# Attention over a long context: the weighted sum of values turned round, in fp32 and four column groups

### What is the reference?

```python
def reference(x, ctx_1024, ...):
    # x: (1, 128, 256), ctx_1024: (1, 12544, 256), all fp32, 16 heads of 16
    x = x + xattn(layernorm(x), ctx_1024, ctx_1024, Wq, Wk, Wv, Wo, bo)
    x = x + attn(layernorm(x), W1, b1, W2, b2)     # causal, 128 tokens, no softmax
    x = x + ffn(layernorm(x), wg, w1, w2)          # 8 experts, the best one per token
    return x

def xattn(xq, xk, xv, Wq, Wk, Wv, Wo, bo):
    q, k, v = proj(xq, Wq), proj(xk, Wk), proj(xv, Wv)
    dot = scaling * jnp.einsum('bmhf,bnhf->bhmn', q, k)
    attn = jax.nn.softmax(dot, axis=-1)
    out = jnp.einsum('bhmn,bnhf->bmhf', attn, v)
    return jnp.einsum('bmhf,ehf->bme', out, Wo_hf) + bo
```

### What was edited?

The values are kept in fp32 with a column of ones (17 columns per head) and become the stationary operand. The exponentials, in fp32, become the moving operand, 128 columns per head. The four heads of a group of four go to four groups of 32 columns of the array, so their results lie in rows 0, 32, 64 and 96 of one PSUM bank. The splits of exponentials and values are gone with the tiles that held them. The rounding of the keys moves from ScalarE to VectorE, and so does the copy of the values. The keys of chunk c+4 are now made after the third and fourth scores of chunk c and the values of chunk c+2 after the first and second; the stacking DMAs wait for the rounded keys alone. After the stream the sum, which lies transposed, is copied to SBUF and transposed back by four TensorE transposes before the division.

```diff
-VP = 3
-VC = VP * HD + 1
-VS = VC + 1
+VC = HD + 1
+CG = 32
...
-        weights_lo = [ssb(f"weights_lo{i}", [P, HH * T], FP16) for i in range(4)]
...
-        v_st = [ssb(f"v_st{i}", [P, KEYT, H, VS], BF16) for i in range(RING)]
-        v_rest = ssb("v_rest", [P, KEYT * D])
+        v_st = [ssb(f"v_st{i}", [P, KEYT, H, VC]) for i in range(RING)]
...
-            if c.has(k - 2 * GC):
-
-
-                sp.wait_ge(s("weights"), Q4 * c.n(k - 2 * GC + 1))
-            else:
-                sp.wait_ge(s("k_hi"), c.n(k + 1))
+            sp.wait_ge(s("k_hi"), c.n(k + 1))
...
-        def pool_values(pool, s, c, k):
-
-            b = c.ring(k)
-            rest = v_rest[:, :].rearrange("p (t h d) -> p t h d", t=KEYT, h=H)
-            pool.wait_ge(s("v_rest"), c.n(k + 1))
-            nc.gpsimd.tensor_tensor(v_st[b][:, :, :, HD:2 * HD], rest,
-                                    zero[:, :].unsqueeze(2).unsqueeze(3).to_broadcast([P, KEYT, H, HD]),
-                                    ALU.add).then_inc(s("v_mid"), 1)
-            pool.wait_ge(s("v_mid"), c.n(k + 1))
-            nc.gpsimd.tensor_tensor(v_st[b][:, :, :, 2 * HD:3 * HD], rest, v_st[b][:, :, :, HD:2 * HD],
-                                    ALU.subtract).then_inc(s("v_ready"), 1)
...
-            pe.wait_ge(s("weights_lo"), Q4 * c.n(0) + (i + 1))
+            pe.wait_ge(s("weights"), Q4 * c.n(0) + (i + 1))
             if i == 0:
                 pe.wait_ge(s("v_ready"), c.n(1))
-            hi = hi_view(weights_f[i][:, :])
             for h in range(HH):
-                for w in (hi, weights_lo[i][:, :]):
-                    mm = nc.tensor.matmul(o_ps[half][:, h * VS:h * VS + VC], w[:, h * T:(h + 1) * T],
-                                          v_st[b][:, t, half * HH + h, 0:VC], start=False, stop=False,
-                                          skip_group_check=True)
+                row, col = divmod(half * HH + h, Q4)[::-1]
+                mm = nc.tensor.matmul(o_ps[0][CG * row:CG * row + VC, col * T:(col + 1) * T],
+                                      v_st[b][:, t, half * HH + h, :], weights_f[i][:, h * T:(h + 1) * T],
+                                      start=False, stop=False, skip_group_check=True)
             mm.then_inc(s("weighted"), 1)
...
-                    if i < 2 and c.has(AHEAD):
-                        pe_keys(pe, s, c, AHEAD, i)
-                    if i >= 2 and c.has(2):
-                        pe_values(pe, s, c, 2, i - 2)
+                    if i < 2 and c.has(2):
+                        pe_values(pe, s, c, 2, i)
+
+                    if i >= 2 and c.has(AHEAD):
+                        pe_keys(pe, s, c, AHEAD, i - 2)
...
-        def act_values(act, s, c, k):
-            b = c.ring(k)
-            act.wait_ge(s("values"), c.n(k + 1))
-            if c.has(k - RING):
-                act.wait_ge(s("weighted"), Q4 * c.n(k - RING + 1))
-            nc.scalar.activation(v_st[b][:, :, :, 0:HD], v_ps3.rearrange("p t (h d) -> p t h d", h=H),
-                                 ACT.Copy).then_inc(s("v_hi"), 1)
...
         def dve_keys(dve, s, c, k):
             b = c.group(k)
+            dve.wait_ge(s("keys"), c.n(k + 1))
+            if c.refills(k):
+                dve.wait_ge(s(f"stack{b}"), 16 * NDMA * (c.fills(k) - 1))
+            nc.vector.tensor_copy(k_hi[b][:, :, c.cols(k)], k_ps3).then_inc(s("k_hi"), 1)
             dve.wait_ge(s("k_hi"), c.n(k + 1))
             nc.vector.tensor_tensor(k_lo[b][:, :, c.cols(k)], k_ps3, k_hi[b][:, :, c.cols(k)].bitcast(F32),
                                     ALU.subtract).then_inc(s("k_lo"), 1)
 
         def dve_values(dve, s, c, k):
             b = c.ring(k)
-            dve.wait_ge(s("v_hi"), c.n(k + 1))
-            if c.has(k - 1):
-                dve.wait_ge(s("v_ready"), c.n(k))
-            nc.vector.tensor_tensor(v_rest[:, :].rearrange("p (t h d) -> p t h d", t=KEYT, h=H),
-                                    v_ps3.rearrange("p t (h d) -> p t h d", h=H), v_st[b][:, :, :, 0:HD],
-                                    ALU.subtract).then_inc(s("v_rest"), 1)
-
-        def dve_weights(dve, s, c, i):
-
-            dve.wait_ge(s("weights"), Q4 * c.n(0) + (i + 1))
-            nc.vector.tensor_tensor(weights_lo[i][:, :], weights_f[i][:, :], hi_view(weights_f[i][:, :]),
-                                    ALU.subtract).then_inc(s("weights_lo"), 1)
...
-                    dve_weights(dve, s, c, i)
-                    if i == 1 and c.has(AHEAD):
+                    if i == 1 and c.has(2):
+                        dve_values(dve, s, c, 2)
+                    if i == 3 and c.has(AHEAD):
                         dve_keys(dve, s, c, AHEAD)
-                    if i == 3 and c.has(2):
-                        dve_values(dve, s, c, 2)
...
+        def dve_attend(dve, s):
+
+            dve.wait_ge(s("weighted"), Q4 * NCH)
+            nc.vector.tensor_copy(o_sb[:, :], o_ps[0][:, :]).then_inc(s("o_sb"), 1)
+
+        o_turned = s_ps[0][:, 0:512].rearrange("p (h c) -> p h c", c=CG)
+
+        def dve_normalise(dve, s):
+
+            dve.wait_ge(s("o_turned"), 1)
+            nc.vector.reciprocal(rden[:, :], o_turned[:, :, HD]).then_inc(s("rden"), 1)
+            dve.wait_ge(s("rden"), 1)
+            nc.vector.tensor_tensor(xa[:, :, :], o_turned[:, :, 0:HD],
+                                    rden[:, :].unsqueeze(2).to_broadcast([P, H, HD]), ALU.mult)\
+              .then_inc(s("attended"), 1)
+
+        def pe_attend(pe, s):
+
+            pe.wait_ge(s("o_sb"), 1)
+            for n in range(Q4):
+                mm = nc.tensor.transpose(s_ps[0][:, n * T:(n + 1) * T], o_sb[:, n * T:(n + 1) * T], ident)
+            mm.then_inc(s("o_turned"), 1)
...
-            den = [o_ps[half][:, 0:HH * VS].rearrange("p (h c) -> p h c", c=VS)[:, :, VC - 1] for half in range(2)]
-            dve.wait_ge(fast("weighted"), Q4 * NCH)
-            for half in range(2):
-                nc.vector.tensor_scalar(den_ok[:, half * HH:half * HH + HH], den[half], FIN, None, ALU.is_lt)\
-                  .then_inc(epi("den_ok"), 1)
-            dve.wait_ge(epi("den_ok"), 2)
+            dve_attend(dve, fast)
+            dve.wait_ge(fast("o_sb"), 1)
+            nc.vector.tensor_scalar(den_ok[:, :], o_sb[:, :], FIN, None, ALU.is_lt).then_inc(epi("den_ok"), 1)
+            dve.wait_ge(epi("den_ok"), 1)
             nc.vector.tensor_reduce(n_ok[:, :], den_ok[:, :], AX_X, ALU.add).then_inc(epi("n_ok"), 1)
+            dve_normalise(dve, fast)
```

More of the change, by code:

```diff
@@ L67 @@
 MAXK = 64
-CONST = {"ident": P, "pair": 2, "eye": H, "causal": P, "head": H // KT, "slot": E * EW}
+CONST = {"ident": P, "pair": 2, "eye": H, "causal": P, "head": H // KT, "slot": E * EW, "den_row": 1}
 EARLY = P + 2 + H
@@ L86, in constants @@
         "slot": np.broadcast_to(np.arange(E * EW), (P, E * EW)),
+        "den_row": (r[:, None] % CG == HD),
     }
@@ L129, in perceiver_kernel @@
         rstd = sb("rstd", [P, 1])
-        ones = sb("ones", [P, 1])
         minus_half = sb("minus_half", [P, 1])
-        zero = sb("zero", [P, 1])
-        den_ok = sb("den_ok", [P, H])
+        o_sb = sb("o_sb", [P, 512])
+        den_ok = sb("den_ok", [P, 512])
+        rden = sb("rden", [P, H])
+        xa = sb("xa", [P, H, HD])
         n_ok = sb("n_ok", [P, 1])
@@ L172, in perceiver_kernel @@
         m2_sb = sb("m2_sb", [P, E, FT, D])
-        xa = sb("xa", [P, H, HD])
-        rden = sb("rden", [P, H])
         xa_t = sb("xa_t", [P, KT, T])
@@ L218, in perceiver_kernel @@
         v_ps3 = v_ps[:, :].rearrange("p (t d) -> p t d", t=KEYT)
-        def hi_view(a):
-            return a.bitcast(BF16).rearrange("p (n t) -> p n t", t=2)[:, :, 1]
         pro = Sems(nc, ctx, "pro")
@@ L229, in perceiver_kernel @@
         ROW_DMAS = 9
-        CLEARED = 5 + RING
+        CLEARED = 3 + RING
         NDMA = NSLOT * (P // PR)
@@ L437, in pool_pass @@
             pool_ctx_lo(pool, s, c, 3)
-            pool_values(pool, s, c, 0)
             pool_ctx_lo(pool, s, c, 4)
-            pool_values(pool, s, c, 1)
             if first:
-                pool.wait_ge(s("v_ready"), 2)
+                pool.wait_ge(s("ctx_lo"), 5)
                 pool_ones(pool, 0, slice(CH, GC * CH), CLEARED + 4)
@@ L447, in body @@
                     pool_ctx_lo(pool, s, c, AHEAD + 1)
-                if c.has(2):
-                    pool_values(pool, s, c, 2)
             chunks(pool, body)
@@ L473, in pe_values @@
                 if c.has(k - 1):
-                    pe.wait_ge(s("v_rest"), c.n(k))
+                    pe.wait_ge(s("v_ready"), c.n(k))
             n = 0
@@ L601, in act_ctx_hi @@
               .then_inc(s("ctx_hi"), 1)
[L603 to L608, removed]
         def stacked(slot, j):
@@ L662, in act_pass @@
             load(act, s, c, 2)
-            act_keys(act, s, c, 0)
             act_ctx_hi(act, s, c, 1)
@@ L670, in act_pass @@
                 act_query_high(act)
-            act_keys(act, s, c, 1)
             load(act, s, c, 4)
@@ L674, in act_pass @@
```

(40 more changed lines are left out.)

### What did one profiled run look like?

One profiled execution on the slowest core, in us unless ns is written; L12 is line 12 of the kernel. 1 busy time (PEld: TensorE's weight loads), 2 busy tenths in 40 slices (PEclk: granted clock), 3 DMA queues, 4 the chain that ended last, 5 costly groups with the idle time before them and its releaser, 6 DMA issues.

```text
span 479.5 us, 13640 instructions
## 1 busy us (share of the span) xinstructions
PE 406.4 (85%) x5465; PEld 368.0 (77%) x5467; DVE 427.3 (89%) x371; ACT 279.9 (58%) x359; POOL 290.9 (61%) x170
## 2 busy tenths in 40 slices
PE   7497989888998898899888988998898889747797
PEld 4497979888888797789777987897888878634344
DVE  4947999999999999999999999999999999973622
ACT  3326767766767576568575766675676767530010
POOL 5538567686768676867677676768676866600000
PEclk9858989999989999899999899998998999987999
DMA  5165876449638756577487476674973555009800
GB/s 192 44 155 131 236 170 147 116 102 253 154 83 207 175 135 180 122 168 211 87 234 153 103 203 153 140 206 92 220 189 79 127 133 129 8 5 357 344 2 12
DMA packets 25378, 71.42 MB, mean 149 GB/s; under 512 B 6144, under 2 KB 7040, under 8 KB 23296
## 3 DMA queue, kind: packets, MB, share of 16 engines
q1 hardware_dynamic: 18576, 58.63, 47.7%
q10 hardware_dynamic: 6768, 12.32, 9.4%
HBM read 33.05 MB, written 0.13 MB: 69 GB/s over the span
## 4 chain that ended last, share of the span: by engine, by line
DVE 33%; issue 25%; POOL 21%; PE 13%; ACT 5%; ACTq 2%; DVEq 1%; DMA 1%; POOLq 0%; SPq 0%
DVE weights_lo L715 22%; POOL ctx_lo L397 10%; POOL v_st L405 9%; ACT weights_f L657 5%; DVE v_rest L708 3%; PE k_ps L462 3%; POOL v_st L409 2%; DVE k_lo L700 2%; DVE kst L642 2%; ACTq L334 2%; PE s_ps L1153 2%; PE s_ps L497 1%; PE k_ps L1172 1%; PE s_ps L1106 1%; PE o_ps L511 1%
## 5 line engine op out<-in xcount | busy, mean ns | idle before, releaser
L715 DVE TENSOR_TENSOR weights_lo<-weights_f 128x1024 f16<-128x1024 f32 x196 | 333.3, 1736 | 6.7 <-ACT weights_f L657 4.3
L657 ACT ACTIVATE weights_f<-s_ps 128x1024 f32<-128x1024 f32 x196 | 200.1, 1025 | 124.5 <-POOL ctx_lo L397 67.5
L405 POOL TENSOR_TENSOR v_st<-v_rest,zero 128x512 bf16<-128x512 f32 x49 | 78.5, 1602 | 115.3 <-DVE v_rest L708 115.3
L497 PE MATMUL s_ps<-q_st,kst 128*128 128x256 f32 x784 | 135.6, 297 | 0.2
L497 PEld LDWEIGHTS s_ps<-q_st,kst 128*128 128x128 f32 x784 | 109.1, 195 | 0.9 <-issue 0.4
L397 POOL TENSOR_TENSOR ctx_lo<-ctx_f,ctx_hi 128x512 fp32r<-128x512 f32 x49 | 104.0, 2122 | 9.3 <-ACT ctx_hi L600 9.2
L511 PE MATMUL o_ps<-v_st,weights_f 128*128 128x49 bf16 x1568 | 100.5, 186 | 8.2 <-DVE weights_lo L715 6.8
L409 POOL TENSOR_TENSOR v_st<-v_rest,v_st 128x512 bf16<-128x512 f32 x49 | 97.3, 1987 | 3.8
L511 PEld LDWEIGHTS o_ps<-v_st,weights_f 128*128 128x128 bf16 x1568 | 86.8, 98 | 16.5 <-DVE weights_lo L715 10.8
L511 PE MATMUL o_ps<-v_st,weights_lo 128*128 128x49 bf16 x1568 | 98.4, 184 | 0.0
L462 PE MATMUL k_ps<-ctx_hi,wk_hi 128*128 128x256 f32 x196 | 47.3, 326 | 48.8 <-POOL ctx_lo L397 41.6
(11 more groups left out here) (133 smaller groups left out, 331.8 us busy)
## 6 DMA issues: line engine op xcount, KB each, us to landing
kst<-k_hi SPq DMA_DIRECT2D x192, 128.0 KB, 3.9
m_sb<-in_m SPq DMA_DIRECT2D x16, 1024.0 KB, 5.6
kst<-k_lo SPq DMA_DIRECT2D x96, 128.0 KB, 3.7
ctx_f<-in_ctx_t ACTq DMA_DIRECT2D x47, 256.0 KB, 3.4
wq_sb<-in_wq SPq DMA_DIRECT2D x1, 768.0 KB, 5.7
w_sb<-in_w SPq DMA_DIRECT2D x1, 768.0 KB, 5.3
ctx_f<-in_ctx_t SPq DMA_DIRECT2D x2, 256.0 KB, 4.3
m_sb<-in_wk SPq DMA_DIRECT2D x1, 256.0 KB, 3.0
```

Source lines behind the costliest of these rows:

```text
L405: nc.gpsimd.tensor_tensor(v_st[b][:, :, :, HD:2 * HD], rest, zero[:, :].unsqueeze(2).unsqueeze(3).to_broadcast([P, KEYT, H, HD]), ALU.add) ...
L497: mm = nc.tensor.matmul(s_ps[half][:, j * 2 * T:(j + 1) * 2 * T], kst[b][:, p, key0:key0 + P], q_st[:, p, :, :].rearrange("p a q -> p (a q ...
L657: nc.scalar.activation(weights_f[i][:, :], s_ps[i % 2][:, :], ACT.Exp).then_inc(s("weights"), 1)
L715: nc.vector.tensor_tensor(weights_lo[i][:, :], weights_f[i][:, :], hi_view(weights_f[i][:, :]), ALU.subtract).then_inc(s("weights_lo"), 1)
```

### How fast was the old version?

| | us |
|---|---|
| median of 3 runs | 482.09 (482.06 to 482.53) |
| the profiled execution, its span | 479.5 |
| busy in it: TensorE matmul | 406.4 (85%) |
| TensorE weight load (overlaps the matmuls) | 368.0 (77%) |
| VectorE | 427.3 (89%) |
| ScalarE | 279.9 (58%) |
| GpSimd | 290.9 (61%) |

### Faster or slower?

Run time went down by 9.2%.

The changed kernel takes 437.77 us (median of 4 runs, 436.55 to 439.26), the kernel before 482.07 us; the ratio is 0.908 (95% interval 0.906 to 0.911). The profiled execution spans 436.2 us against 479.5 us. The time lies inside the range forecast (402 to 450 us), 24 us above the 414 us named as likeliest.

The account below looks back on a forecast made before the run. VectorE was taken to bound the loop at about 8.1 us a chunk, then TensorE at 6.65: 482 - 71 (49 chunks) + 1 for the end = 412, put at 414 us for transfer waits, range 402 to 450.

Parts of the forecast that it names:

- VectorE's own work bound the kernel: Streaming loop: four splits of exponentials and two subtractions for keys and values keep VectorE busy 8.1 to 8.6 us a chunk.
- its four subtractions cost 1.80 us each: Old kernel's loop: each of VectorE's four splits of exponential tiles per chunk was priced at 1.80 us.
- TensorE comes next: Changed loop: TensorE is the next bound; its 40 fp32r matmuls at 0.12 us take 4.8 us a chunk.
- the four column groups overlap at 128 moving columns: Weighted sum: 64 records at 0.026 us, halved from the epilogue's 0.052 us at 256 columns, 1.7 us a chunk.
- The other side: Weighted sum: column groups don't overlap, TensorE needs 11.6 us a chunk, kernel about 655 us; chance of slower 0.10.
- Its price for a record: Weighted sum without overlap: a record costs its two passes in full, 0.107 us, or 6.8 us a chunk.
- handovers cost 0.15 us a chunk: TensorE in the changed loop: handovers raise its 6.5 us a chunk to about 6.65 us.
- The sum: Whole kernel: 49 chunks at 6.65 for 8.1 us save 71 us; 482 - 71 + 1 = 412 us.
- The 2 us put on for transfers that stack the keys: Loop: waits on the stacking transfers, whose lead shortens, raise the forecast from 412 to 414 us.
- The end: After the stream: a copy, four transposes and a wider comparison more, four small operations fewer, about +1 us.
- the start: Before the stream of chunks: the change costs near zero.

### Why was the prediction right, and where a step missed?

**The main cause.** Before, a chunk took 8.14 us because VectorE's four subtractions of exponentials and GpSimd's three operations took turns, and VectorE was never free. Alone, a subtraction takes 1.21 us and the three GpSimd operations 1.30, 1.04 and 1.16 us, together 8.3 us a chunk (a little overlaps at their ends); side by side the subtraction has a mean of 1.80 us. The timeline of the kernel before (start us, duration us) has them in turns:

```profile
240.48 3.19 DVE L715 TENSOR_TENSOR weights_lo<-weights_f 128x1024 f16<-128x1024 f32 x2
243.60 0.68 DVE L700 TENSOR_TENSOR k_lo<-k_ps,k_hi 128x512 fp32r<-128x512 f32 x1
244.20 3.78 DVE L715 TENSOR_TENSOR weights_lo<-weights_f 128x1024 f16<-128x1024 f32 x2
...
240.64 1.95 POOL L405 TENSOR_TENSOR v_st<-v_rest,zero 128x512 bf16<-128x512 f32 x1 [2.90 <-DVE v_rest L708]
242.67 2.03 POOL L409 TENSOR_TENSOR v_st<-v_rest,v_st 128x512 bf16<-128x512 f32 x1
244.66 2.24 POOL L397 TENSOR_TENSOR ctx_lo<-ctx_f,ctx_hi 128x512 fp32r<-128x512 f32 x1
```

GpSimd's three operations last 1.95, 2.03 and 2.24 us here, and VectorE's four subtractions 7 us. The old kernel without GpSimd's two value operations took 419 us, without VectorE's four subtractions 412 us, against 482 us with both; both put back into the changed kernel gave 486 us, VectorE's alone 441 us. With either part gone TensorE has no gap left and a chunk takes 6.64 us. The change takes both parts away, and what is left is TensorE's 7.17 us a chunk in its new form: 482 us became 438 us. The Trainium skill (SBUF — State Buffer, "SBUF: two separate sides") says that VectorE operations with two inputs in SBUF and GpSimd operations hold one shared pair of ports exclusively, for a whole instruction. These runs agree: the subtraction, with both inputs in SBUF, goes from 1.21 us to a mean of 1.80 us, while VectorE's subtraction of the keys, with one input in PSUM, stays at 0.68 to 0.69 us.

**That VectorE's own work bound the kernel, 8.1 to 8.6 us a chunk: half right.** VectorE was never free, busy 99 of 100 us, and after the change it is busy 29 and nothing waits for it between 100 and 330 us. But its own work is four subtractions of 1.21 us and two of 0.68 us, 6.2 us a chunk, less than TensorE's 6.64. The other 1.9 us were GpSimd's turns, which the prediction doesn't have: it counts GpSimd's work as time that falls away, not as part of the bound.

**That its four subtractions cost 1.80 us each: the mean in the trace, but not their price.** It includes the time in which GpSimd held them up. That this did no harm to the forecast is luck: the change took both engines' work away, and the period before was measured anyway. The same figure made me expect 537 us for putting the subtractions back into the changed kernel; it was 441 us.

**That TensorE comes next, at 0.12 us for each of 40 matmuls: right,** 4.8 us of the chunk.

**That the four column groups overlap at 128 moving columns, at 0.026 us a record (half of what a record with 256 columns takes in the experts' products): right,** 0.0273 us. With the groups visited four times in a row instead of in turn, the kernel took 568 us. The other side, no overlap and 655 us, didn't come true because each group goes on every 0.109 us for itself while its neighbours run. Its price for a record, 0.107 us, was close to that 0.109, though the working given for it, half of four times 0.052, makes 0.104.

**That handovers cost 0.15 us a chunk: too small, and this is the term that missed.** They cost 0.62 us: two bursts of small matmuls, 0.31 us each. At each passage the next weight load isn't hidden: going in, it starts with its matmul and not 0.12 us ahead, and coming out, it starts 0.2 us after the start of the last small matmul. With four bursts a chunk the period was 7.80 us, with two 7.17, with one 6.86. With one full-width fp32 matmul for each four small ones, and so no column groups, it was 6.57 us and the kernel took 410 us. The Trainium skill (TensorEngine Tiling (Array Packing), "Key Properties") says that changing the tiling mode drains TensorE, while changing the tile doesn't; the runs with one, two and four bursts and the full-width run agree in the time lost, and 0.31 us is what in and out cost here. That the array is empty in between can't be seen, as the trace's ends of matmuls are modelled.

**The sum.** With 7.17 for the forecast's 6.65 us a chunk, 49 x 0.52 = 25 us are missing; the forecast's sum was 412 us, and 412 + 25 = 437 us is near the measured 438. The 2 us put on for transfers that stack the keys were not needed: the only wait on one in the loop is 0.2 us. The end cost 1.5 us more (about 1 forecast), the start 0.7 us (near zero forecast).

**What the change gave back.** TensorE's old form of the weighted sum, once nothing holds it up, has a period of 6.64 us; the new form 7.17 us. The new form is 0.53 us a chunk, 26 us by the period, dearer on the engine that is now the bound; the streams as measured differ by 22 us (347.0 us against 324.9 in the old kernel without VectorE's four subtractions), in part because that one waited 3.6 us for a transfer that stacks keys. The two passages, 0.62 us, are more than the whole difference: without them a chunk would take 6.55 us, an estimate from 7.17 less 0.62. With one burst a chunk instead of two the kernel took 427 us.

### What carries over to other kernels?

Before pricing an operation by its mean duration, compare it with the shortest: where they differ (1.21 and 1.74 us over the kernel before), look for another engine that holds it up, as taking that one's work away may pay as much (419 us against 412 us here). The median can hide it: with both engines' work put back into the changed kernel it was 1.21 us beside a mean of 1.64 us (from 200 to 300 us). When small matmuls go into column groups, count how often TensorE changes between them and the full array, and gather them in as few bursts as the buffers allow: here each way in and out cost 0.31 us, and the order within a burst (another group each time) was worth 131 us. A busy share near 100% doesn't prove a bound: with VectorE's subtractions put back into the changed kernel it was busy 99.5 of 100 us, and the kernel lost 3 us.

### What did the hardware show that I had not expected?

- With four matmuls in a row for the same column group, those of the next group start while the group before still has three records to start (202.522 against the last at 202.844 us), so even a bad order overlaps in part: 0.069 us a record instead of 0.109 (the period of 9.85 us less 4.8 and 0.62, over 64 records).
- Which engine pays for the turns depends on who comes first. With VectorE's four subtractions put back into the changed kernel, GpSimd's one operation kept its median of 1.28 us and VectorE waited (mean 1.38 us); with only two of them back, GpSimd's median was 1.80 us and VectorE's mean 1.57 us. The period was 7.18 and 7.17 us.
- The mean granted clock of TensorE from 200 to 300 us rose from 0.96, with 88.75 of 100 us busy, to 1.00 with no gap; with both engines' work put back into the changed kernel it stayed at 1.00 with 92.5 of 100 us busy.
